# Rounding the masked expert activations on ScalarE in stages of their own, the shared expert as one stacked tile, and a new order of all stages

## The edit

1. Mask keeps only its four masked blocks on DVE. The second choice's blocks go into tiles of PT (the attention's probabilities, idle by then), so that the two choices no longer share a tile.
2. A new stage round on ACT rounds the four blocks of a choice, each as a copy to fp32r that waits for its mask; a new stage low on DVE takes the four differences, each waiting for its round.
3. The shared expert is stacked: its weights and its hidden block are computed twice, on rows 0 to 63 and 64 to 127. ACT rounds all 128 rows into one tile, and DVE overwrites rows 64 to 127 with the difference, so that the one tile holds high and low parts. w2's copy on rows 64 to 127 has its low weight set to zero. One output block takes two products in place of three. The bias, formerly the row of ones, is added by ACT in sp and gt of w2 s.0.
4. Three more loads (b_s1 twice in one, b_s2 as three rows, w_s2 a second time) and one less; POOL clears one tile less and sets 64 rows of one low-weight block to zero. POOL's w1split now comes first and w2split before the first xbo; both were spread between them.
5. All places are new. The order that they give, where it matters:

The core of the diff:

```diff
+        shared = sb("shared", [P, S], F32R)
+        mask_f = [masked[:, j, :] for j in range(NK)] + [PT[:, PT_TILES - NK + j, :] for j in range(NK)]
...
-            load(w2_in[0:H, NK], w_s2, ffnw_in)
-            load(w2_in[ONE_UNIT:ONE_UNIT + 1, NK], row(b_s2), ffnw_in)
+            for r in range(2):
+                load(w2_in[r * H:(r + 1) * H, NK], w_s2, ffnw_in)
...
+                    step(pool.tensor_tensor(w2_lo[H:P, NK], w2_lo[H:P, NK].bitcast(F32), w2_lo[H:P, NK].bitcast(F32), ALU.subtract))
...
                         else:
-                            units = [(NK, shared_hi[:], shared_lo)]
+                            units = []
+                            pe.matmul(t[:], lhsT=w2_lo[:, NK, o:o + D], rhs=shared[:], start=True, stop=False)
+                            last = pe.matmul(t[:], lhsT=w2_hi[:, NK, o:o + D], rhs=shared[:], start=False, stop=True)
...
                         for j, hi, lo in units:
-                            if first:
-                                pe.wait_ge(dve_done, dve_at("mask", s, k - 1, MASK_ORDER.index(("h", j)) + 1))
+                            if first and k > 0:
+                                pe.wait_ge(act_done, act_at("round", s, k - 1, j + 1))
...
+                elif stage == "round" and k == 2:
+                    if b > 0:
+                        act.wait_ge(stream_full, chunk_no(b - 1, 1, 0))
+                        act.wait_ge(dve_done, dve_at("low", b - 1, 2))
+                    act.wait_ge(act_done, act_at("w1", b))
+                    step(act.activation(shared[:], hid[:, NK, :], ACT.Copy))
+                elif stage == "round":
+                    if b > 0:
+                        act.wait_ge(stream_full, chunk_no(b - 1, k + 1, chunks(b - 1)))
+                        act.wait_ge(dve_done, dve_at("low", b - 1, k))
+                    else:
+                        act.wait_ge(scores_full, B * NH)
+                    for j in range(NK):
+                        act.wait_ge(dve_done, dve_at("mask", b, k, j + 1))
+                        step(act.activation(mask_hi[:, k * NK + j, :], mask_f[k * NK + j], ACT.Copy))
...
-                elif stage == "round":
+                elif stage == "low" and k == 2:
                     if b > 0:
                         dve.wait_ge(stream_full, chunk_no(b - 1, 1, 0))
-                    dve.wait_ge(act_done, act_at("w1", b))
-                    step(dve.tensor_copy(shared_hi[:], hid[:, NK, :]))
-                    settle()
-                    step(dve.tensor_tensor(shared_lo, hid[:, NK, :], shared_hi[:].bitcast(F32), ALU.subtract))
+                    dve.wait_ge(act_done, act_at("round", b, 2))
+                    step(dve.tensor_tensor(shared[H:P, :], hid[H:P, NK, :], shared[H:P, :].bitcast(F32), ALU.subtract))
+                elif stage == "low":
...
+                    for j in range(NK):
+                        dve.wait_ge(act_done, act_at("round", b, k, j + 1))
+                        step(dve.tensor_tensor(mask_lo[:, k * NK + j, :], mask_f[k * NK + j], mask_hi[:, k * NK + j, :].bitcast(F32), ALU.subtract))
...
-                    for what, j in MASK_ORDER:
-                        u = k * NK + j
-                        if what == "m":
-                            if k == 0:
-                                dve.wait_ge(act_done, act_at("w1", s, 0, j + 1))
-                            step(dve.scalar_tensor_tensor(masked[:, j, :], Ib[:, k, c, :], cst[:, C_EXPERT + j:C_EXPERT + j + 1],
-                                                          hid[:, j, :], ALU.is_equal, ALU.mult))
-                        elif what == "h":
-                            step(dve.tensor_copy(mask_hi[:, u, :], masked[:, j, :]))
-                        else:
-                            step(dve.tensor_tensor(mask_lo[:, u, :], masked[:, j, :], mask_hi[:, u, :].bitcast(F32), ALU.subtract))
+                    for j in range(NK):
+                        if k == 0:
+                            dve.wait_ge(act_done, act_at("w1", s, 0, j + 1))
+                        step(dve.scalar_tensor_tensor(mask_f[k * NK + j], Ib[:, k, c, :], cst[:, C_EXPERT + j:C_EXPERT + j + 1],
+                                                      hid[:, j, :], ALU.is_equal, ALU.mult))
```

More of the change, by code:

```diff
@@ L54 @@
 NB = B
-ONE_UNIT = H
 LAST = 2 * NB - 1
@@ L113 @@
 }
 FIRST_FFN = {
[L116 to L118 removed]
+    ("halves", 0, 0): (None, 62.92, 57.89, None), ("round", 0, 2): (None, 73.16, None, None),
+    ("low", 0, 2): (None, None, 74.6, None), ("round", 0, 0): (None, 79.37, None, None), ("low", 0, 0): (None, None, 85.28, None),
@@ L164, in act_steps @@
         return len(TAIL[k]) * len(parts(i))
+    if stage == "round":
+        return NK if k < 2 else 1
     if stage in ("gt", "halves"):
@@ L183, in dve_steps @@
     return {"ln1": 9, "ln1x": 8, "clear": 10, "prep": 7, "kproj": 3, "vproj": 1, "setup2": 13, "q": 1, "S": 1, "norm": 3,
-            "o": 10, "o2x": 8, "lg": 12, "lgx": 4, "round": 2, "mask": 3 * NK}.get(stage, 0)
+            "o": 10, "o2x": 8, "lg": 12, "lgx": 4, "low": NK if k < 2 else 1, "mask": NK}.get(stage, 0)
 def pool_steps(stage, i, k):
-    return {"xbo": 1, "w1split": 2, "lgx": 4, "w2split": 2, "ones": NG, "vput": NG}.get(stage, 0)
+    return {"xbo": 1, "w1split": 2, "lgx": 4, "w2split": 3, "ones": NG, "vput": NG}.get(stage, 0)
 def parts(s):
@@ L581, in ffn_stage @@
                     if k == 0:
-                        pe.wait_ge(dve_done, dve_at("round", s))
+                        pe.wait_ge(dve_done, dve_at("low", s, 2))
                     for q in chunk_order(s, k):
@@ L870, in _ @@
                         act.wait_ge(dve_done, dve_at("mask", s - 1, 1))
-                        act.wait_ge(dve_done, dve_at("round", s - 1))
+                        act.wait_ge(dve_done, dve_at("low", s - 1, 2))
                     else:
@@ L875, in _ @@
                         t = await_product(act, (stage, s, j))
-                        rows = slice(0, P if j < NK else H)
-                        step(act.activation(hid[rows, j, :], t[rows, :], ACT.Gelu, bias=cols[rows, V_B1 + j:V_B1 + j + 1]))
+                        step(act.activation(hid[:, j, :], t[:], ACT.Gelu, bias=cols[:, V_B1 + j:V_B1 + j + 1]))
+                elif stage == "round" and k == 2:
[13 more added lines that the diff above has]
+                        step(act.activation(mask_hi[:, k * NK + j, :], mask_f[k * NK + j], ACT.Copy))
                 elif stage == "tail" and k == 0:
@@ L908, in _ @@
                     act.wait_ge(stream_full, chunk_no(s, k, 1) + 1)
-                    step(act.activation(st_g[u], CT[u][1][:], ACT.Tanh, scale=0.5))
+                    step(act.activation(st_g[u], CT[u][1][:], ACT.Tanh, bias=half_s2[:, 2:3] if k == 0 else 0.0, scale=0.5))
                     if s >= NB:
                         act.wait_ge(stream_full, chunk_no(s, k, 2) + 1)
-                        step(act.activation(st_a[u], CT[u][2][:], ACT.Tanh, scale=0.5))
+                        step(act.activation(st_a[u], CT[u][2][:], ACT.Tanh, bias=half_s2[:, 0:1] if k == 0 else 0.0, scale=0.5))
                 elif stage == "sp":
@@ L920, in _ @@
                     act.wait_ge(stream_full, chunk_no(b, k, 0) + 1)
-                    step(act.activation(st_b[u], CT[u][0][:], ACT.Softplus))
+                    step(act.activation(st_b[u], CT[u][0][:], ACT.Softplus, bias=cols[:, V_BS2 + 1:V_BS2 + 2] if k == 0 else 0.0))
                 if (stage, b, k) in act_at.before:
```

79 lines of the change are left out of this document (44 added, 35 removed), and 18 rows, old and new, of tables (FFN_PLACES, PLACES).

## The computation

```python
logits = gelu(xf @ w_r1 + b_r1) @ w_r2 + b_r2        # top 2 of 8, weights renormalised
for _ in range(2):
    ctx = concat([integrated, v])                     # v is zero in the first iteration
    shared_ctrl = gelu(ctx @ w_s1 + b_s1) @ w_s2 + b_s2
    x_s, v_s = inl(shared_ctrl, integrated, v, mu)    # sigmoid, softplus, sigmoid of three parts
    hidden = gelu(ctx @ w1[expert] + b1[expert])      # for each of the two chosen experts
    x_r, v_r = inl(hidden @ w2[expert] + b2[expert], integrated, v, mu)
    x_next = sw * x_s + (1 - sw) * sum(weight * x_r); v_next likewise
    halt = sigmoid(gelu(x_next @ w_h1 + b_h1) @ w_h2 + b_h2)
    integrated += halt * (gelu(x_next @ w_f1 + b_f1) @ w_f2 + b_f2) * integration_weight
    v = v_next
```

## Where the time went without the edit

| | us |
|---|---|
| median of 3 runs | 424.98 (422.77 to 432.2) |
| profiled execution | 426.16 |
| its span, first to last instruction | 424.2 |

### One profiled run, no edit

How to read it: one execution, slowest core, us unless ns; L and a number is a source line. 1 busy time by engine, 2 the same in 40 slices (tenths; PEclk the granted TensorE clock), 3 DMA queues, 4 the chain that set the end, 5 groups by cost and what they waited for, 6 DMA issues and landing times. The chain is left out here.

```text
span 424.2 us, 5310 instructions
## 1 busy us (share of the span) xinstructions
PE 357.9 (84%) x1577; PEld 221.4 (52%) x1592; DVE 317.8 (75%) x721; ACT 208.3 (49%) x349; POOL 45.5 (11%) x57
## 2 busy tenths in 40 slices
PE   7877688877787875199898989999999999999955
PEld 2233433332331333067566566776776776776734
DVE  7576667755751456898999999989949969959742
ACT  2532365375493676357272655535426526335421
POOL 9125410102103040040000000000000000000000
PEclk9995799999996998589899999999999999999966
DMA  3710000000000000000000000000000000000000
GB/s 107 185 42 1 5 1 3 2 1 5 0 3 3 0 1 2 0 0 0 2 1 2 0 1 2 1 0 2 0 0 2 1 26 0 0 26 1 0 25 26
DMA packets 10579, 5.06 MB, mean 12 GB/s; under 512 B 4244, under 2 KB 10487, under 8 KB 10551
## 3 DMA queue, kind: packets, MB, share of 16 engines
q1 hardware_dynamic: 10551, 4.72, 4.2%
HBM read 3.54 MB, written 1.05 MB: 11 GB/s over the span
## 5 line engine op out<-in xcount | busy, mean ns | idle before, releaser
L595 PE MATMUL bank<-qs,w_hi 128*128 128x512 f32 x160 | 71.2, 445 | 0.0
L596 PE MATMUL bank<-qs,w_lo 128*128 128x512 f32 x160 | 63.3, 395 | 0.0
L1129 DVE SCALAR_TENSOR_TENSOR masked<-Ib,cst,hid 128x512 f32<-128x512 bf16 x64 | 47.9, 768 | 0.0
L1044 DVE TENSOR_REDUCE m_tok<-bank 128x4 f32<-128x308 f32 x64 | 28.5, 474 | 21.3 <-PE bank L680 21.0
L600 PE MATMUL bank<-KB,w_hi 128*128 128x512 f32 x160 | 43.2, 392 | 0.0
L1134 DVE TENSOR_TENSOR KB<-masked,qs 128x512 fp32r<-128x512 f32 x64 | 42.3, 681 | 0.0
L694 PE MATMUL bank<-qs,KB 128*77 128x512 f32 x64 | 29.5, 484 | 12.4 <-ACT PT L837 6.1
L837 ACT ACTIVATE PT<-bank 77x512 f32<-77x512 f32 x64 | 34.7, 592 | 9.9 <-PE bank L694 9.1
L765 ACT ACT_TABLE_LOAD x29 | 37.2, 1283 | 1.2 <-PEq L1245 0.7
L680 PE MATMUL bank<-KB,qs 128*128 128x308 f32 x64 | 26.8, 451 | 10.4 <-DVE qs L1001 9.2
L877 ACT ACTIVATE hid<-bank,cols 128x512 f32<-128x512 f32 (+1 forms) x40 | 27.1, 688 | 17.3 <-PE bank L565 13.7
(11 more groups left out here) (222 smaller groups left out, 635.7 us busy)
## 6 DMA issues: line engine op xcount, KB each, us to landing
x_tok<-in_x_dram SPq DMA_DIRECT2D x4, 256.0 KB, 3.3
hid<-in_L_ffn_expert_w_dram SPq DMA_DIRECT2D x1, 768.0 KB
out_dram<-x_tok SPq DMA_DIRECT2D x3, 256.0 KB, 2.3
masked<-in_L_ffn_expert_w_dram SPq DMA_DIRECT2D x2, 256.0 KB
wf_sb<-in_L_ffn_w_f_dram SPq DMA_DIRECT2D x2, 128.0 KB
qs<-mT SPq DMA_DIRECT2D x16, 8.0 KB
out_dram<-x_tok SPq DMA_DIRECT2D x2, 128.0 KB, 1.8
ctx_tok<-in_ctx_dram SPq DMA_DIRECT2D x1, 154.0 KB
```

Of the source, the lines that this page charges most:

```text
L595: pe.matmul(t[:], lhsT=w2_hi[:, j, o:o + D], rhs=hi, start=(k == 0), stop=False)
L596: pe.matmul(t[:], lhsT=w2_lo[:, j, o:o + D], rhs=hi, start=False, stop=False)
L1044: step(dve.tensor_reduce(heads, t[:, 0:NS * KL].rearrange("p (j k) -> p j k", j=NS), AX_X, ALU.max))
L1129: step(dve.scalar_tensor_tensor(masked[:, j, :], Ib[:, k, c, :], cst[:, C_EXPERT + j:C_EXPERT + j + 1], hid[:, j, :], ALU.is_equal, ALU.mult))
```

## Expected

DVE was taken to bound the first iteration's FFN steps, PE the second's, latencies attention. 2.8 + 6.0 + 3.3 + 5 = 17.1 us off 426.16 gave 409.1, said as 409; range 399 to 420.

## Timing with the edit

Run time went down by 4.7%.

The changed kernel takes 404.56 us (median of four runs; 402.95 to 412.19), where the kernel before took 428.59 in the runs beside it. Its ratio is 0.953, with a 95% interval of 0.944 to 0.962, so it is clearly faster. The prediction was 409, with a range of 399 to 420. The profiled execution of after took 402.95 us with a span of 401.0, against 426.16 and 424.2 before: 23.2 us less, where the sum of the prediction had 17.1. The time lies in the range, but the terms of the sum do not lie where the sum put them.

What follows compares the result with a forecast made beforehand.

Steps and rivals of the forecast that it cites:

- Two products for three: Shared expert in the FFN steps: PE loses 0.69 us in each of four second-iteration steps, 2.8 us gained.
- Rounding moved to ACT: First-iteration FFN steps: DVE loses nine casts, 3.9 us per step, ACT gains 5.6; 6.0 us gained in all.
- So PE is late next: First-iteration steps: with DVE lightened, PE's busy time less the two products sets the step, 69.6 us for 75.6.
- rival (b): ACT takes DVE's place in the first iteration, late 1 us or more per step: 8.5 us less, 418; chance 0.16.
- may be up to 1 us late per step: First iteration: ACT reaches the tail's GELUs late behind softplus, roundings and a table load; PE's ring takes up part.
- its own sign of being wrong: Profile sign against the forecast: PE waits for ACT's GELUs or roundings in each step.
- Between attention and FFN: From the last batch's router to the head of step 1: fewer DVE casts there, 3.3 us gained, ends 2 and 4.3.
- Attention, orders: Attention part: stages only change places, 5 us gained, ends 9 and -6.
- one chain: Batch 2 in attention: its last pv group goes first, 5.4 us for division, output, layernorm and router.
- slower rival (c): ev at the head of ACT's queue stops each of four batches, 4.9 us each: 434; chance 0.10.
- The start: Set-up before the first pv: POOL's splits to the front and values behind xbo2 change nothing; warm products 0.

Runs made afterwards that it cites:

- the shared block: Changed kernel with the shared block's rounding ahead of the previous step's tanh on ACT and its difference ahead of the first mask's on DVE: 408.66 us, one profile.
- the second rounding: Changed kernel with ACT's rounding of the second mask behind the GELUs of tail and next w1, DVE's differences behind the next mask: 416.22 us, one profile.
- the last seam: Changed kernel with the last batch's broadcasts behind the first FFN products, ACT's and DVE's stages there reordered accordingly: 404.60 us, ratio 0.947.
- the swapped tables: Two kernels: the kernel before with the new attention and set-up orders, ratio 0.973; the changed kernel with the old ones, ratio 0.976.
- the pv move: Last pv group ahead of the next batch's scores, ev ahead of its exps. Undone in the changed kernel: 413.19 us, 0.967; alone in the kernel before: ratio 1.001.

## Looking back

### Why the prediction was right, and where it was wrong

Two terms came out near their size and two did not: steps 1 to 3 gave 3.4 us less than forecast, attention 7.3 more and the start 3.1 that nobody had counted. That the time still lies in the range is in part luck, since the first miss is set off by the others.

**Two products for three: right in the second iteration.** 0.69 us per step was the price, and the third product costs 0.69 to 0.70 in steps 4 to 6. Between the two kernels these steps shrank by 0.45, 0.76 and 0.48; with the last step's 0.64, which can't be told from its clock, 2.3 of the 2.8. Why two of them gave less than 0.69 stays open. In the first iteration, where the forecast's step was PE's busy time less 0.46, the products are worth nothing.

**Rounding moved to ACT: right in direction, mis-sized, and the failed step is "So PE is late next".** PE's busy time in steps 1 to 3 came out as forecast (22.01 + 22.47 + 25.07 = 69.55 for 69.6), but it is not the bound. Two things stand in place of it. DVE kept 21.4 us, not 20.3: its nine casts were priced at 0.431 us each, their duration, while they hold up the next instruction by 0.33. And DVE waits for ACT within the step (0.84 us for the tanh), which now rounds, loads a table and does the tail's GELUs before the tanh that DVE needs. PE's wait can be moved from w1 to the head and back, but it doesn't go (the experiments on the shared block and on the second rounding). The reading that is left, argued from these and not shown by itself, is that in steps 1 and 2 a chain DVE, ACT, DVE sets the pace, a weaker form of rival (b). The prediction had worked out that ACT "may be up to 1 us late per step", about what w1 shows (0.41, 0.55 and 1.44 us), and put it at nothing in its 6.0; PE's waits for ACT's GELUs were its own sign of being wrong. Step 3 is a case of its own. PE was busy 25.49 of 25.70 us there before, more than DVE, so DVE was not its bound to begin with. It got longer than in the trace of before, 26.5 for 25.7 (26.1 in the three other kernels with the old code), and neither the products nor the place of the rounding change it; what sets it was not isolated.

**Between attention and FFN: right in size.** 3.3 us was the term, with ends of 2 and 4.3; from the end of the last pv group to the head of step 1 it is 2.88 in the profiled pair (the other kernels with the old code take 49.6 to 50.0 us there, those with the new code and order 45.3 to 46.4, so it can be 3 to 5). The chain moved by 1.7 for "about 2": the first masked product comes 29.0 us behind the last pv group in place of 30.7. The rest is DVE's casts: put back, they make step 0 4.2 us longer, and what PE is given ahead of DVE there comes to nothing (the last seam).

**Attention, orders: the term that was mis-sized most.** 5 us gain forecast, between 9 gained and 6 lost; 12.3 measured, by the orders (the swapped tables). The prediction followed one chain, pv of batch 2, and priced it at 5.4: that batch got 5.7 us shorter, and 4.2 come back with the pv move undone. It put the two batches before at nothing, and they gave 4.3 and 4.8. It left out o2r, which it had named for the upper end only; put back, that costs 6.3. These prices can't be added up to the 12.3, since the pace of the scores, undone by itself, costs 29.6: each is a price in the new order with all the rest in place. That is what the prediction did not see at all. Alone in the kernel before, the pv move leaves the time as it was, and PE's and ACT's part of the order together lose 2%. The slower rival (c) did not come: ev waits 1.1 to 1.5 us in the first three batches (3.2 to 4.0 before), under the 3 us from which it decides, and 3.1 in the last, where no exps stand behind it.

**The start.** It was priced at nothing. 3.1 us came of it in the profiled pair, most of which other runs of the same orders don't repeat.

### What to carry to other kernels

Where three engines take their work in fixed order, a wait at the head of one queue costs what stands behind it, so count every such wait, in every batch (here o2r's as well as the one behind pv), and not one chain; and test an order as a whole, since half of a good one can be worse than the old, and single moves undone (4.8, 6.3 and 29.6 us here) don't add up to its gain. Before an engine is called the next bound, price what it is freed of by the distance between starts and not by durations, and look for the chain through several engines that stays when each of them has time to spare. A product added again is a cheap test of whether PE is the bound of a stage.

### What the runs showed of the hardware

A DVE cast of 128x512 lasts 0.42 us and takes 0.33 us of the queue; nine of them raised a step's busy time by 2.94 us. Most steps of the same code repeat to some 0.04 us between runs, while totals differ by several us; the start and the last step, with its clock, are where the profiles differ.

A bias operand made a tanh or softplus of ACT 0.09 us longer (softplus 598 to 687 ns). In after, tanh:

```profile
L934 ACT ACTIVATE m_tok<-bank 128x512 f32<-128x512 f32 x15 | 8.9, 594 | 1.6 <-PE bank L611 1.1 <-DVE KB L1143 0.5
L934 ACT ACTIVATE m_tok<-bank,half_s 128x512 f32<-128x512 f32 x8 | 5.5, 688 | 0.0
```

DVE's masks slow down while GpSimd writes the router's diagonals, and GpSimd with them. In after four masks at 162.35 take 5.09 us in place of 2.75, and a diagonal beside them 1.48 in place of 1.04:

```profile
162.35 5.09 DVE L1160 SCALAR_TENSOR_TENSOR PT<-Ib,cst,hid 128x512 f32<-128x512 bf16 x4
...
176.94 2.75 DVE L1160 SCALAR_TENSOR_TENSOR masked<-Ib,cst,hid 128x512 f32<-128x512 bf16 x4 [0.29 <-ACT hid L887]
```

```profile
141.97 1.04 POOL L549 TENSOR_TENSOR diag_i<-cst,idxf 128x512 bf16<-128x512 f32 x1
...
163.96 1.48 POOL L549 TENSOR_TENSOR diag_i<-cst,idxf 128x512 bf16<-128x512 f32 x1
```

The Trainium skill, SBUF — State Buffer, section SBUF: two separate sides, says that the two engines share a port pair as an exclusive lock, held for a whole instruction by a DVE instruction with two SBUF inputs against a GpSimd one that reads SBUF, so that one of the two blocks. The trace agrees that they take turns: the masks end at 163.10, 164.55, 165.99 and 167.44, the diagonals between them at 164.00, 165.44 and 166.89, always 0.9 us behind a mask, and the next mask 0.55 behind a diagonal. A mask and a diagonal together so take 1.45 us; alone, masks start 0.66 us apart and diagonals 1.00, together 1.66, so some 0.1 us of each (an estimate from these distances) is not blocked.
